# Attention rounds regrouped and the last output block finished tile by tile in a fused attention and LoRA layer

### What does this kernel compute?

```
# x: (4, 2048, 4096) f32; 32 heads, key width 128 + 64 rotary, value width 128
h   = layernorm(x)
q   = rmsnorm(h @ w_qa) @ w_qb                    # 1536 -> 32*(128+64)
kv  = h @ w_kva; k_c = rmsnorm(kv[..., :512])
k, v = split(k_c @ w_kvb)                         # 512 -> 32*(128+128)
q_rope, k_rope = rope(...)                        # k_rope shared by all heads
P   = softmax((q_nope k_nope^T + q_rope k_rope^T) * 192**-0.5)
x   = x + layernorm((P @ v) @ w_o)
xf  = layernorm(x)
g   = top-2 softmax gate of xf @ W_router.T       # 8 experts, rank 16
y   = xf @ W_base.T + b_base + ((xf @ A_e) * g_e) @ B_e * 2
out = x + layernorm(y)
```

### What does the change do?

- In even rounds TensorE makes a whole unit of keys or values; in odd rounds none. Query matmuls are spread unevenly over the rounds (six in round 0, none in round 15).
- Score tiles go in eight pairs (0,1), (2,3), ...: the rotary part of the odd one follows that of the even one. Before there were seven pairs and two single ones.
- The softmax sums move to round 4, the guard uses the other slot and comes behind the next scores in round 10; VectorE empties Qb in rounds 1, 9 and 14, and multiplies by the reciprocal in round 11.
- GpSimd adds the two sets of squares; TensorE makes two products for the guard, not four.
- The weight casts of the layers (DRAM to DRAM) are issued with up to two in a head, and the first two weight pieces are loaded without waiting for the last key and value unit.
- The transpose of the gated vector comes after part 4 of its block, not part 2. x + attention is stored in quarters. Output pieces of the first half start at part 3 of a block.
- The last block is done tile by tile: both halves of a tile in turn, then its statistics, norm, addition and store.

```diff
-    USES = ["S0", "S1", "SUM"] + [f"S{r}" for r in range(2, 11)] + ["GUARD"] + [
-        f"S{r}" for r in range(11, 16)]
-    FIRST, SECOND = (0, 3, 5, 7, 9, 12, 14), (1, 4, 6, 8, 10, 13, 15)
-    QSTART = [0, 3, 5, 7, 10, 12, 15, 17, 19, 22, 24, 27, 29, 31, 34, 36, 36]
+    USES = [f"S{r}" for r in range(0, 6)] + ["SUM"] + \
+        [f"S{r}" for r in range(6, 12)] + ["GUARD"] + \
+        [f"S{r}" for r in range(12, 16)]
+    QROUNDS = [6, 1, 1, 4, 2, 1, 2, 1, 1, 5, 4, 1, 3, 2, 2, 0]
+    QSTART = [sum(QROUNDS[:r]) for r in range(KT + 1)]
@@ t_scores
-        if r in SECOND:
+        if r % 2 == 1:
             t_nope(t, h, r, False).then_inc(s_sc, 1)
             return
...
-        if r in FIRST:
-            t_slot_free(t, h, f"S{r + 1}")
-            t_rope(t, h, r + 1, True)
+        t_slot_free(t, h, f"S{r + 1}")
+        t_rope(t, h, r + 1, True)
@@ t_guard
-        g = SL[0]
-        t.matmul(g[:, 0:S // 8], ones128, sq_k, start=True, stop=False)
-        t.matmul(g[:, 0:S // 8], ones128, sq_kr, start=False, stop=True)
-        t.matmul(g[:, 512:512 + Q // 8], ones128, sq_q, start=True, stop=False)
-        t.matmul(g[:, 512:512 + Q // 8], ones128, sq_qr,
-                 start=False, stop=True).then_inc(s_gmm, 1)
+        g = SL[slot("GUARD")]
+        t.matmul(g[:, 0:S // 8], ones128, sq_k, start=True, stop=True)
+        t.matmul(g[:, 512:512 + Q // 8], ones128, sq_q,
+                 start=True, stop=True).then_inc(s_gmm, 1)
@@ t_attention
-                if r == 1 and h >= 1:
+                if r + 1 < KT:
+                    t_scores(t, h, r + 1)
+                elif h + 1 < NH:
+                    t_scores(t, h + 1, 0)
+                if r == 4 and h >= 1:
                     t_slot_free(t, h, "SUM")
                     t_sums(t, h - 1)
                 if r == 10 and h + 1 < NH:
                     t_guard(t, h + 1)
...
-                if h + 1 < NH:
+                if h + 1 < NH and r % 2 == 0:
                     t_kv_half(t, h + 1, r)
+                    t_kv_half(t, h + 1, r + 1)
@@ s_attention
-                if r == 1 and h >= 1:
-                    s_sum_log(s, h - 1)
...
+                if r == 4 and h >= 1:
+                    s_sum_log(s, h - 1)
-                if r % 2 == 1 and h + 1 < NH:
+                if r % 2 == 0 and h + 1 < NH:
                     s_kv_out(s, h + 1, r // 2)
-                if r == 1 and h >= 1:
+                if r == 10 and h >= 1:
                     s_sum_recip(s, h - 1)
@@ v_attention
-                if r in (4, 9, 14) and pn < NP:
-                    v_query_out(v, pn, 3 * (h % 2) + r // 5)
-                if r == 10 and h + 1 < NH:
+                if r in (1, 9, 14) and pn < NP:
+                    v_query_out(v, pn, 3 * (h % 2) + (1, 9, 14).index(r))
+                if r == 9 and h + 1 < NH:
                     v_guard(v, h + 1)
-                if r == 3 and h >= 1:
+                if r == 11 and h >= 1:
                     v_head_out(v, h - 1)
...
-                if 11 <= r <= 14 and h % 2 == 0 and pn < NP:
-                    v_rope(v, pn, r - 11)
+                for part in range(4):
+                    if (9, 11, 16, 17)[part] == 16 * (h % 2) + r and pn < NP:
+                        v_rope(v, pn, part)
@@ g_squares
+        g.tensor_tensor(out=sq_q, in0=sq_q, in1=sq_qr, op=ALU.add).then_inc(s_gch, 1)
...
+        g.tensor_tensor(out=sq_k, in0=sq_k, in1=sq_kr, op=ALU.add).then_inc(s_sqk, 1)
@@ g_attention
+    CAST = [min(NH, h + h // 4) for h in range(NH + 1)]
-            g_cast_piece(g, h)
+            for piece in range(CAST[h], CAST[h + 1]):
+                g_cast_piece(g, piece)
@@ layers
+    def wplace(pc):
+        return (pc + 1) % 3
+    def part_of(st, b, i):
+        return divmod(i, 4) if (st, b) != (3, NOB - 1) else (i % 2, i // 2)
...
-                    if i == 2 and router_of(st, b):
+                    if i == 4 and router_of(st, b):
                         t_h_transpose(t, *router_of(st, b))
...
+    def s_last_norm(s, tau):
+        s.wait_ge(s_lmv, tau + 1)
+        s.activation(out=rs4[1][:, tau:tau + 1], in_=mv4[1][:, tau, 1:2], func=AF.Ln,
+                     bias=eps_col).then_inc(s_lll, 1)
+        s.wait_ge(s_lll, tau + 1)
+        s.activation(out=rs4[1][:, tau:tau + 1], in_=rs4[1][:, tau:tau + 1], func=AF.Exp,
+                     scale=-0.5).then_inc(s_lrs, 1)
+        s.wait_ge(s_lnm, tau + 1)
+        for c in range(4):
+            z = zr[1][:, tau, c * 1024:(c + 1) * 1024]
+            s.activation(out=z, in_=z, func=AF.Identity, scale=rs4[1][:, tau:tau + 1],
+                         bias=nm4[1][:, tau:tau + 1]).then_inc(s_la, 1)
@@ new
+    def v_last_norm(v, tau):
+        v.wait_ge(s_lst, tau + 1)
+        v.bn_aggr(out=mv4[1][:, tau, :], in_=stt[1][:, tau, :]).then_inc(s_lmv, 1)
...
+    def v_last_out(v, tau):
+        v.wait_ge(s_x1l[tau], 32)
+        for c in range(4):
+            j = 4 * tau + c
+            v.wait_ge(s_la, j + 1)
+            if j >= NOT:
+                v.wait_ge(s_td[j % NOT], 16 * (j // NOT))
+            elif j >= 6:
+                v.wait_ge(s_wd, 62)
+            v.tensor_tensor(out=OT[j % NOT], in0=zr[1][:, tau, c * 1024:(c + 1) * 1024],
+                            in1=x1r[:, tau, c * 1024:(c + 1) * 1024],
+                            op=ALU.add).then_inc(s_tc, 1)
@@ v_layers
+                    if (st, b) == (3, NOB - 1):
+                        if i % 2 == 1:
+                            v_block_out(v, st, b, i // 2)
+                            v_last_norm(v, i // 2)
+                        elif i >= 2:
+                            v_last_out(v, i // 2 - 1)
+                        continue
...
-        v_stage_norm(v, 11, 1)
-        for j in range(16):
-            tau, c = divmod(j, 4)
-            v.wait_ge(s_a4, 8 + 2 * tau + c // 2 + 1)
...
+        v_last_out(v, 3)
@@ y_layers
-        sy.wait_ge(s_kvu, 8 * NH)
         sy.wait_ge(s_qu, 6 * NP)
         for pc in range(64):
             st, m = divmod(pc, 16)
+            if pc == 2:
+                sy.wait_ge(s_kvu, 8 * NH)
```

More of the change, by code:

```diff
@@ L722, in build_program, with slot @@
     Qb = psB.enter_context(nc.psum_tensor("Qb", [128, 512], F32))
-    USES = ["S0", "S1", "SUM"] + [f"S{r}" for r in range(2, 11)] + ["GUARD"] + [
-        f"S{r}" for r in range(11, 16)]
-    FIRST, SECOND = (0, 3, 5, 7, 9, 12, 14), (1, 4, 6, 8, 10, 13, 15)
-    QSTART = [0, 3, 5, 7, 10, 12, 15, 17, 19, 22, 24, 27, 29, 31, 34, 36, 36]
+    USES = [f"S{r}" for r in range(0, 6)] + ["SUM"] + \
[3 more added lines that the diff above has]
+    QSTART = [sum(QROUNDS[:r]) for r in range(KT + 1)]
     QCOL = [2 * ND, 2 * ND, 0, 0, ND, ND]
+    def slot(use):
+        return USES.index(use) % 2
     def slot_of(r):
-        return USES.index(f"S{r}") % 2
+        return slot(f"S{r}")
     def t_slot_free(t, h, use):
@@ L825, in t_guard @@
             t_slot_free(t, h - 1, "GUARD")
-        else:
-            t.wait_ge(s_sqkr, 2)
-        g = SL[0]
-        t.matmul(g[:, 0:S // 8], ones128, sq_k, start=True, stop=False)
-        t.matmul(g[:, 0:S // 8], ones128, sq_kr, start=False, stop=True)
-        t.matmul(g[:, 512:512 + Q // 8], ones128, sq_q, start=True, stop=False)
-        t.matmul(g[:, 512:512 + Q // 8], ones128, sq_qr,
-                 start=False, stop=True).then_inc(s_gmm, 1)
+        g = SL[slot("GUARD")]
+        t.matmul(g[:, 0:S // 8], ones128, sq_k, start=True, stop=True)
+        t.matmul(g[:, 512:512 + Q // 8], ones128, sq_q,
+                 start=True, stop=True).then_inc(s_gmm, 1)
     def t_values(t, h, r):
@@ L850, in t_sums @@
         for c in range(2):
-            inst = t.matmul(SL[0][:, c * 512:(c + 1) * 512], ones128,
+            inst = t.matmul(SL[slot("SUM")][:, c * 512:(c + 1) * 512], ones128,
                             acc_b[:, c * 512:(c + 1) * 512], start=True, stop=True)
@@ L916, in s_sum_log @@
             s.wait_ge(s_out, h)
-        s.activation(out=lns_f, in_=SL[0][:], func=AF.Ln,
+        s.activation(out=lns_f, in_=SL[slot("SUM")][:], func=AF.Ln,
                      scale=LNSCALE).then_inc(s_ln, 1)
@@ L987, in v_guard @@
         v.wait_ge(s_gmm, h + 1)
-        v.reduce_max(out=gmax[:, 0:1], in_=SL[0][:, 0:S // 8], axis=AX.X)
-        then_read(v, v.reduce_max(out=gmax[:, 1:2], in_=SL[0][:, 512:512 + Q // 8],
+        v.reduce_max(out=gmax[:, 0:1], in_=SL[slot("GUARD")][:, 0:S // 8],
+                     axis=AX.X)
+        then_read(v, v.reduce_max(out=gmax[:, 1:2],
+                                  in_=SL[slot("GUARD")][:, 512:512 + Q // 8],
                                   axis=AX.X))
@@ L1056, in g_squares @@
         g.tensor_tensor(out=sq_q, in0=qs, in1=qs, op=ALU.mult).then_inc(s_gch, 1)
-        g.wait_ge(s_gch, 2 * h + 1)
+        g.wait_ge(s_gch, 4 * h + 1)
         for c in range(2):
@@ L1062, in g_squares @@
         inst.then_inc(s_gch, 1)
+        g.wait_ge(s_gch, 4 * h + 2)
```

(134 more changed lines are left out.)

### Where does the old version spend its time?

One profiled execution on the slowest core, in us unless ns is written; L12 is line 12 of the kernel. 1 busy time (PEld: TensorE's weight loads), 2 busy tenths in 40 slices (PEclk: granted clock), 3 DMA queues, 4 the chain that ended last, 5 costly groups with the idle time before them and its releaser, 6 DMA issues.

```text
span 2538.1 us, 36515 instructions; the slowest of 8 cores (2529.9 to 2538.1 us)
## 1 busy us (share of the span) xinstructions
PE 2377.0 (94%) x12896; PEld 1077.7 (42%) x13154; DVE 1355.5 (53%) x1625; ACT 1043.2 (41%) x1133; POOL 244.8 (10%) x384
## 2 busy tenths in 40 slices
PE   5899998999999999999999997999999999999994
PEld 2344444444444444444444443444445444444442
DVE  7668645676777766777777674100233233432224
ACT  2452124666666666666666664000223221130002
POOL 2100000111110111111101110000000000101000
PEclk9899999999999999999999999999999999999997
DMA  9945622566557665765676449744655756667764
GB/s 152 170 77 92 95 34 40 78 90 78 76 78 93 87 76 78 94 74 77 80 94 85 56 59 177 185 156 143 216 182 190 213 178 203 197 209 237 217 197 166
DMA packets 53023, 322.29 MB, mean 127 GB/s; under 512 B 13936, under 2 KB 18032, under 8 KB 34928
## 3 DMA queue, kind: packets, MB, share of 16 engines
q0 software_dynamic: 40720, 176.28, 44.8%
q1 hardware_dynamic: 12128, 143.67, 17.7%
HBM read 429.07 MB, written 92.27 MB: 205 GB/s over the span
## 4 chain that ended last, share of the span: by engine, by line
PE 80%; DVE 7%; DMA 4%; issue 4%; ACT 2%; DVEq 0%; POOL 0%; ACTq 0%; POOLq 0%; SPq 0%
PE MB L1227 32%; PE Qb L816 9%; PE PC L842 7%; PE SL L754 7%; PE UP L322 7%; PE SL L763 5%; PE KVb L795 4%; PE KA L264 4%; PE KVb L802 4%; DMA xp<-xb 2%; ACT PT L910 2%; DMA wp<-wo_s 1%; DVE wtmp L445 1%; DMA wkva_b<-wkva 1%; DVE ropes L955 1%
## 5 line engine op out<-in xcount | busy, mean ns | idle before, releaser
L910 ACT ACTIVATE PT<-SL,negB 128x1024 bf16<-128x1024 f32 x512 | 570.3, 1115 | 358.4 <-PE SL L763 182.7
L1007 DVE TENSOR_TENSOR acc<-acc,PT 128x1024 f32<-128x1024 f32 x416 | 511.0, 1228 | 273.8 <-ACT PT L910 269.4
L1227 PE MATMUL MB<-wp,ln2T 128*128 128x512 bf16 x2002 | 452.9, 380 | 3.3 <-DVE ofh L1484 0.7
L1227 PE MATMUL MB<-wp,out_all 128*128 128x512 bf16 x2004 | 443.4, 380 | 8.8 <-DMA wp<-wo_s 6.6
L816 PE MATMUL Qb<-q_cT,wqb 128*128 128x512 bf16 x1120 | 319.1, 380 | 9.9 <-DVE ropes L955 7.3
L842 PE MATMUL PC<-PT,v 128*128 128x512 bf16 x1011 | 301.7, 379 | 13.3 <-DVE oc L1014 7.1
L754 PE MATMUL SL<-q_nT,k_nT 128*128 128x512 bf16 x962 | 291.1, 379 | 16.6 <-DVE negB L991 13.8
L1227 PEld LDWEIGHTS MB<-wp,out_all 128*128 128x128 bf16 x2048 | 199.8, 98 | 244.8 <-issue 9.2
L1227 PEld LDWEIGHTS MB<-wp,ln2T 128*128 128x128 bf16 x2048 | 199.6, 98 | 239.0 <-issue 4.9
L1487 DVE BATCH_NORM_STATS2 stt<-ofh 128x6 f32<-128x512 bf16 x128 | 88.8, 694 | 345.5 <-ACT ofh L1357 338.5
L1484 DVE TENSOR_TENSOR ofh<-MB,ex 128x512 bf16<-128x512 f32 x64 | 43.9, 686 | 248.4 <-PE MB L1238 248.4
(11 more groups left out here) (167 smaller groups left out, 1849.8 us busy)
## 6 DMA issues: line engine op xcount, KB each, us to landing
wp<-wo_s SPq DMA_DIRECT2D x32, 2048.0 KB, 10.3
wp<-wb_s SPq DMA_DIRECT2D x32, 2048.0 KB, 11.2
wo_s<-wo POOLq DMA_DIRECT2D x16, 2048.0 KB, 22.4
wb_s<-wbt POOLq DMA_DIRECT2D x16, 2048.0 KB, 22.5
wqb<-wqb POOLq DMA_DIRECT2D x16, 1152.0 KB, 15.7
xp<-xb POOLq DMA_DIRECT2D x64, 256.0 KB, 10.6
x_own<-xt POOLq DMA_DIRECT2D x24, 512.0 KB, 25.1
wqa<-wqa POOLq DMA_DIRECT2D x12, 1024.0 KB, 10.6
```

Of the source, the lines that this page charges most:

```text
L910: s.activation(out=PT[e % NPT], in_=SL[slot_of(r)][:], func=AF.Exp, bias=negB[h % 2], scale=CSCALE).then_inc(s_exp, 1)
L1007: v.tensor_tensor(out=acc_b if r == KT - 1 else acc_f, in0=acc_f, in1=PT[e % NPT], op=ALU.add).then_inc(s_add, 1)
L1227: inst = t.matmul(MB[tt][:], act, WP[pc % 3][:, k2, :], start=(k == 0), stop=(k == 31 and st < 2))
```

### What were the times without the change?

| what | value |
|---|---|
| three timed runs | 2549.88, 2764.99, 2925.53 us |
| the profiled execution's own time | 2539.62 us |
| its span, slowest core (the cores: 2529.9 to 2538.1) | 2538.1 us |
| TensorE, VectorE, ScalarE, GpSimd busy | 94%, 53%, 41%, 10% |
| TensorE busy in 400 to 1300 us (inside the heads) | 857.8 of 900 us |
| two heads, copy of PC at 1394.91 to copy at 1467.71 us | 72.8 us |
| mean granted TensorE clock, 8 cores | 0.984 to 0.989 |
| last matmul ends | 2504.2 us |
| chain that ended last, share of TensorE | 80% |

### Faster or slower?

Faster: a run takes 3.2% less time than it did.

The changed kernel takes 2464.69 us (2464.25 to 2465.34). Its ratio to the kernel before is 0.9681, interval 0.9655 to 0.9707: 3.2% faster. The ratio is taken against undisturbed runs of the kernel before, 2549.88 and 2542.08 us, about 2546 (later undisturbed runs of it took 2538 to 2544); its higher times, and one of 2901.95 us with four guard products and three of 2553.63 to 2596.93 with whole units alone, are of runs with a lower clock on some cores.

The account below looks back on a forecast made before the run. The prediction took TensorE to bound the kernel nearly everywhere. Gains of 31 + 8 + 12 + 17 = 68 us from a start of 2545 us gave 2477 us, range 2450 to 2512.

Parts of the forecast that it names:

- the price of the waits in the heads: Heads: four TensorE waits cost 1.33 us each a head, 41 us over 31 heads; three quarters, 31 us, would be gained.
- The 42 us of idle time in 900: Heads: TensorE is busy 857.8 of 900 us, leaving 42 us idle, of which four waits make 33.0.
- the four waits: Heads, in 900 us: TensorE waits for KVb (11.2 us), the guard (11.0), the copy of PC (5.4) and Qb (5.4).
- The guard now has most of a round before its slot is needed: Heads: most of a round between the guard's product and the score needing its slot should end an 11.0 us wait.
- Two guard products and one rotary group fewer, 8 us: Heads: less TensorE work, about 0.25 us a head, gives 8 us.
- The two waits around the layers, 12 us: Hand-over and layers: waits for the first weights (6.6 us) and of the transpose for the gated vector (5.4) end.
- The tail, a gain of 17 us: After the last matmul: 33.9 us shrink to 15 to 19, as only the last tile is left; gain about 17.
- The way to the other side: Heads: VectorE's additions fall behind, exponentials' slots make new waits of 2 us a head, 62 us: 2540 us, no gain.
- The sum, 68 us: Whole kernel: gains of 31 and 8 us in heads, 12 around the layers and 17 in the tail, 68 us together.
- The start at 2545: Whole kernel: time before taken as 2545 us, from the lowest timed run, 2549.88, and the profiled one, 2539.62.

### Why the time was inside the range, and which terms were wrong

- **The main cause.** TensorE stopped waiting inside the 32 heads. They give 57.7 of the 75.3 us between the two profiles: 29 heads went from 1054.8 to 1000.0 us, 33.6 of that idle time (34.85 to 1.25 us) and 21.1 busy time. It takes two parts together. One is that keys and values are made by whole units in even rounds, so that ScalarE has a full round to empty the one PSUM buffer; the other is the uneven spread of the query matmuls, with VectorE's work moved to suit it. With half units put back 29 heads took 1054.6 us, as before, and the kernel 2521.1; the 25 us that it is still faster lie outside the heads. With the even spread put back 29 heads took 1035.7 us and the kernel 2496.2. With whole units alone added to the old kernel 29 heads took 1058.0 us and the kernel 2543.5, against about 2546. The new score pairs and the new place of the sums were not tried alone, nor was the work at the hand-over and at the end, which is read from the stages only.
- **The step that failed: the price of the waits in the heads.** The prediction counted 41 us of waits in 31 heads, took three quarters of them, 31 us, since some wait would move elsewhere, and added 8 us of work saved: 39 us, where the heads gave 57.7. No wait moved: the idle time went by 33.6 us in 29 heads, about 36 in 31. And the busy time went by 21.1 us, about 22.6 in 31 heads, where 8 were put down. The term put at nothing was what a wait costs beyond its idle time. A matmul lasts 379 ns, and in a stream the next one follows after 216; when TensorE stops, the last 0.16 us of the matmul before is overlapped by nothing and is booked as busy. The rows of waits name 72 stops in 29 heads of the kernel before, which makes about 12 us (an estimate: 72 times 0.16); with the 8 us of work saved that is near the 21. With half units put back, this busy part (27.8 us in 29 heads) was as large as the idle part (26.8). Of the Trainium skill, TensorE: Matmul & The Clock Gate, section Single matmul latency, gives a single matmul of N columns (398 + N) / 2.4 ns, which is a constant of about 166 ns on top of its columns; the 163 ns here agree.
- **The 42 us of idle time in 900: too many.** They were read on a core that lacks records of matmuls. On core 3, which has them all, TensorE is busy for 868.4 of 900 us, and the four waits are 31.4 and not 33.0 us. That changes the 41 us by 2.
- **"The guard now has most of a round before its slot is needed": the wait went, but did not need that.** With whole units alone on the old kernel, the guard in its old place, TensorE's wait for it already fell from 11.0 to 1.5 us in 900: a whole unit of values now stands between its product and the score that needs the slot. That this is the reason is argued from the order of the matmuls.
- **Two guard products and one rotary group fewer, 8 us: the prediction gives no source for it, and only one part of it was tried.** With four guard products put back 29 heads took 2.2 us longer. The rotary group was not tried alone; by the starts, which lose 0.10 us before four rotary matmuls and 0.11 at them, it is worth 0.21 us a head, 6 us (an estimate), so the sum may well be right.
- **The two waits around the layers, 12 us: right for themselves, wrong in sum.** The wait for the first weights (6.6 us) went, and the hand-over is 6.9 us shorter; the wait of the transpose (5.4 us) went too. But the layers as a whole became 7.1 us longer, since a term was put at nothing: the store of x plus attention in quarters, queued between the loads of x, delays those loads (VectorE waits 67.1 us for them in place of 43.8) and starves TensorE in the third stage. With the store in one piece the wait is 49.5 us and the kernel took 2449.6: this part of the change costs 15 us, about a sixth of what the rest gains.
- **The tail, a gain of 17 us: 14.8 measured, partly by luck.** It is 19.1 us, just above the top of the 15 to 19 given, with two misses against each other. The last matmul ends at 2443.7, but VectorE reaches the last tile only at 2449.3, 5.6 us later: it takes 8.9 us a tile (2422.5, 2431.4, 2440.4, 2449.3), with 1.5 us of waiting for ScalarE's norm in each, where TensorE takes 7.1. In return the span ends 4.4 us after the last addition, and not the 9.5 of before.
- **The way to the other side did not come.** VectorE does stand in round 1 (4.98 us idle in one case) and works the additions off later; TensorE waited for none of it.
- **The sum, 68 us, came close by luck.** The heads were put 19 us too low, the layers 12 and the tail 2 too high; the stretch ahead of the heads gave 3 us, for which nothing was put down. That makes the 75 us between the profiles; 2546 and 2464.7 are 81 apart. The start at 2545 held.

### What carries over to other kernels?

Where one PSUM buffer is filled by one engine and emptied by another behind other work, fill it in one go and leave it a round; count 0.16 us beside the idle time of each stop of TensorE. The gain of one such step may appear only with another: here whole units alone only moved the waits, to the copy of PC, to Qb and to the exponentials. Before idle time is read from a window, compare the counts of matmuls and weight loads: on the slowest core before, 122 missing records made 11 us of idle time that was none. A store split and queued between loads that feed the critical engine should be measured by itself.

### What did the runs show of the hardware?

- With half units put back, a stop of TensorE that the profile books at 0.12 us held up the next matmul by 0.28 us. The rest is hidden in "busy", so the length of a head says more than the rows of waits.
- A change to the 64-row rotary matmuls and back shows in the starts of the changed kernel. Two score matmuls take 0.43 us (702.67 to 703.10), but 0.53 ahead of rotary ones. Four rotary ones, which overlap in pairs, take 0.54 where two pairs at the stream's pace would take 0.43:

```profile
702.67 0.59 PE L758 MATMUL SL<-q_nT,k_nT 128*128 128x512 bf16 x2
703.10 1.06 PE L805 MATMUL KVb<-wkvb,k_cT 128*128 128x128 bf16 x16
...
704.64 0.59 PE L758 MATMUL SL<-q_nT,k_nT 128*128 128x512 bf16 x2
705.17 0.61 PE L767 MATMUL SL<-q_rT,krope 64*128 64x512 bf16 x4
705.71 1.25 PE L819 MATMUL Qb<-q_cT,wqb 128*128 128x512 bf16 x5
```

  Of the Trainium skill, TensorEngine Tiling (Array Packing), section Key Properties, says that a change of tiling mode drains TensorE; the trace agrees, with 0.10 and 0.11 us.
- With 1 MB stores of x plus attention split in four, the loads of 256 KB beside them that stand on the chain of the third stage (1950 to 2200 us) land 10.9 to 13.4 us after their issue, before 10.2 to 11.4. The page's median for them is 10.6 us, before and after alike, so that a median does not show it.
